# Attention values as fp32 products in four column groups, denominators by one-hot columns

## Chip, cores and metric

One core of a Trainium2 chip runs the kernel. The metric is the device time of one execution in microseconds. Before the change it is 1726.07 us, the median of 3 runs (1725.61 to 1729.82).

## The reference, cut to what matters

A decoder layer on x of shape (4, 512, 512): causal self-attention with 16 heads of 32 and ALiBi slopes, then a quantised linear part, then a mixture of 32 experts of which each token takes 8. The change lies in the attention alone:

```
scores = einsum('bhqd,bhkd->bhqk', q, k) / sqrt(32)
attn = softmax(scores + (bias + causal)[None], axis=-1)
out = einsum('bhqk,bhkd->bhqd', attn, v)
out = out.transpose(0, 2, 1, 3).reshape(B, S, D)
return out @ wo + bo
```

All of it is fp32.

## The kernel before

The program has two parts. `dense_part` goes through the four batches one after the other: attention, output projection, layer norm, two quantised linear layers, second norm, routing to experts. `expert_part` then works off 160 tiles of 128 tokens; it starts when the dense part has ended. Each engine has its own written-out program, and semaphores (`Signal`, whose `at(b, n)` is the count to wait for in batch b) order the engines against each other. Nothing is planned at run time: each engine does its instructions in the order in which they stand.

Products that must be as good as fp32 are made of fp16 halves: a value is a high half plus a remainder, and three products (`three`, L840 on) stand for one.

Attention of a batch runs head by head. `scores_T` (TensorE) makes the scores of a head turned, keys on the partitions: for key tile j the queries from 128 j on, so 512, 384, 256 and 128 columns, 1280 in all, and a mask product of 128 columns on each diagonal block. Two heads have a PSUM region each (three banks). ScalarE (`exponentials`) takes the exponential of a region twice, as fp32 into p32 (L498) and as fp16 into p_hi (L501). VectorE (`remainder`, L750) subtracts them into p_lo. `values` then makes, for each query tile t and each key tile j up to t, three products with the probabilities stationary (128 x 128) and 33 or 32 columns of V moving: 30 a head. The 33rd column of v_hi is one, so the row sums come out beside the values. VectorE (`normalised`) inverts the four row sums of a head (L756) and multiplies (L759) into o32, which has tokens on the partitions.

The order on VectorE in the loop is: normalise head h, remainder of head h+2. ScalarE's fp32 exponential waits for the remainder two heads before, TensorE's values for the remainder of their own head. After the last head TensorE turns o32 by 16 fp32 transposes (L838), ScalarE and VectorE split it into t_hi (L439) and t_lo (L560), and TensorE makes the output projection with Wo (L845 to L847). The loop over pairs of heads is a loop of the engine (`Fori`); so is that over batches 0 to 2, and batch 3 stands behind it.

Beside it GpSimd splits seven experts' weights per batch into halves (L403 to L410), with SyncE loading the next and storing the last. Behind these, in GpSimd's order, stand the powers of the layer norms (L369). VectorE ends a batch with the routing; its second half (`route_rest`, L698 to L710) stands behind the score maxima of the next batch, and uses o32 as a scratch buffer. Q, K and V of the next batch are filled in between the quantised layers (`fill`); V is split there into v_hi (ScalarE, L449) and v_lo (VectorE, L571).

In the prologue one product of four fp32 matrices with 512 moving columns (L977) folds a bias.

## Time and profile before

| | before |
|---|---|
| time, median of 3 runs | 1726.07 us |
| profiled execution | 1724.87 us, span 1723.0 us |
| TensorE busy | 1213.8 us, 70% |
| VectorE busy | 1057.6 us, 61% |
| GpSimd busy | 962.9 us, 56% |
| ScalarE busy | 609.9 us, 35% |
| mean granted TensorE clock | 0.822 |

The span runs from the first to the last instruction of the profiled execution. Busy shares are means over stages that have different limits, so they are read by stretch. PE is TensorE, PEld its weight loads, DVE VectorE, ACT ScalarE, POOL GpSimd, SP SyncE; L750 is line 750 of the kernel before. A releaser ("<-DVE p_lo L750") is what ended an engine's idle time.

### The profile page before, as it was taken

The page shows a single profiled execution, that of the slowest core. Times are in us where ns is not written, and L with a number is a line of the kernel's source. Part 1 is how long each engine was busy: PE and PEld are TensorE (multiplying, and loading weights), DVE is VectorE, ACT ScalarE, POOL GpSimd, SP SyncE. Part 2 cuts the span into 40 slices and gives each one's busy share as a digit, 9 for nine tenths or more (in the row PEclk, how much of TensorE's full clock was granted, in tenths as well). Part 3 has the DMA queues.
Part 4 walks back from the last instruction along what each step waited for, and adds up shares of the span by engine and source line. Part 5 has one row for each costly group of instructions (what it writes and reads, how often), then busy time and mean ns, then how long its engine had stood idle before and what let it go on. Part 6 is the DMA issues. An engine that isn't in the chain of part 4 may idle for free. (4 is left out here: it accounts for less than half of the span.)

```text
span 1723.0 us, 32776 instructions
## 1 busy us (share of the span) xinstructions
PE 1213.8 (70%) x9312; PEld 724.2 (42%) x9321; DVE 1057.6 (61%) x2640; ACT 609.9 (35%) x1074; POOL 962.9 (56%) x671
## 2 busy tenths in 40 slices
PE   0957675558675477745763204999999999999998
PEld 0435443335333254323542202555555555555554
DVE  3379666987777887679957614444444444445443
ACT  2126144054431361431614202433433344434443
POOL 1179435782436853357914463565665665666664
PEclk9975688656896657977566556999999999999999
DMA  7455315551245530256410266887887887877776
GB/s 240 136 187 178 104 38 153 183 183 56 54 75 188 185 131 25 46 133 213 158 38 0 58 123 185 179 201 193 191 212 187 189 211 191 195 160 145 131 142 93
DMA packets 158839, 245.11 MB, mean 142 GB/s; under 512 B 22176, under 2 KB 99040, under 8 KB 158736
## 3 DMA queue, kind: packets, MB, share of 16 engines
q1 hardware_dynamic: 113328, 151.78, 29.4%
q0 software_dynamic: 41104, 84.24, 24.7%
q10 hardware_dynamic: 4352, 8.45, 1.5%
q8 instruction: 22, 0.36, 0.1%
q14 instruction: 33, 0.27, 0.1%
HBM read 142.21 MB, written 90.24 MB: 135 GB/s over the span
## 5 line engine op out<-in xcount | busy, mean ns | idle before, releaser
L1189 POOL DMA_INDIRECT out<-y,idx_s x160 | 254.2, 1589 | 202.6 <-issue 80.4
L1449 PE MATMUL ps<-wbuf,hT 128*128 (+1 forms) x800 | 216.2, 382 | 0.0
L1426 PE MATMUL ps<-wbuf,xT 128*128 x640 | 210.3, 329 | 0.2 <-issue 0.2
L1427 PE MATMUL ps<-wbuf,xT 128*128 x640 | 210.1, 328 | 0.0
L1428 PE MATMUL ps<-wbuf,xT 128*128 x640 | 210.0, 328 | 0.0
L1341 DVE SCALAR_TENSOR_TENSOR h<-th,ps 128x192 f32<-128x192 f32 x160 | 56.5, 353 | 226.6 <-ACT th L1205 226.6
L750 DVE TENSOR_TENSOR p_lo<-p,p_hi 128x1280 f16<-128x1280 f32 x64 | 180.5, 2823 | 23.9 <-ACT p_hi L501 14.8
L1175 POOL DMA_INDIRECT xg<-x_rows,idx_g x160 | 156.9, 981 | 65.7 <-issue 31.7
L1205 ACT ACTIVATE th<-ps 128x192 f32<-128x192 f32 x160 | 52.8, 330 | 310.1 <-PE ps L1428 310.1
L386 POOL DMA_INDIRECT table<-pay,pos x128 | 125.0, 977 | 41.3 <-issue 41.3
L403 POOL TENSOR_TENSOR wst<-fw,wscb 128x1536 f16<-128x1536 f32 x28 | 82.9, 2962 | 86.7 <-DMA split_w<-wst 47.5
L888 PE MATMUL ps<-v_hi,p_hi 128*128 (+1 forms) x640 | 70.4, 192 | 80.0 <-DVE p_lo L750 79.8
L873 PE MATMUL ps<-qop,kop 113*128 (+4 forms) x256 | 96.0, 452 | 31.5 <-DMA qop<-m_row 19.5
L498 ACT ACTIVATE p<-ps 128x1280 f32<-128x1280 f32 x64 | 79.2, 1238 | 107.5 <-DVE p_lo L750 73.0
L1337 DVE COPY xT<-ps 128x1024 f16<-128x1024 f16 x160 | 109.3, 683 | 11.1 <-PE ps L1404 10.7
L1449 PEld LDWEIGHTS ps<-wbuf,hT 128*128 128x128 f16 (+1 forms) x800 | 71.3, 97 | 105.7 <-issue 68.6
L1404 PE MATMUL ps<-eye16b,xg 128*128 128x128 f16 x1280 | 101.0, 223 | 15.8 <-DMA xg<-x_rows,idx_g 6.2
L1222 ACT ACTIVATE y<-ps,gcol 128x512 f32<-128x512 f32 x160 | 109.0, 682 | 2.1 <-PE ps L1449 2.1
L405 POOL TENSOR_TENSOR wst<-fw,wst 128x1536 f16<-128x1536 f32 x28 | 104.0, 3713 | 2.2
L739 DVE TENSOR_REDUCE mx<-ps 128x1024 f32 (+3 forms) x128 | 95.3, 816 | 14.4 <-PE ps L863 14.1
L367 POOL TENSOR_TENSOR ve<-mv,eps 128x4 f32<-128x4 f32 x12 | 2.4, 198 | 174.5 <-DVE mv L550 145.3
L861 PE MATMUL ps<-kop,qop 112*128 (+4 forms) x256 | 72.3, 365 | 37.0 <-DVE counts L686 21.5
(256 smaller groups left out, 2959.0 us busy)
## 6 DMA issues: line engine op xcount, KB each, us to landing
wbuf<-split_w SPq DMA_DIRECT2D x224, 160.0 KB
split_w<-wst SPq DMA_DIRECT2D x28, 768.0 KB, 5.6
split_w<-wst SPq DMA_DIRECT2D x28, 512.0 KB, 3.8
fw<-w SPq DMA_DIRECT2D x28, 384.0 KB, 3.4
fw<-v SPq DMA_DIRECT2D x28, 384.0 KB, 4.4
act<-w SPq DMA_DIRECT2D x28, 256.0 KB, 3.3
act<-w SPq DMA_DIRECT2D x56, 128.0 KB, 3.6
xa<-x_in SPq DMA_DIRECT2D x4, 1024.0 KB, 9.7
```

What stands on the lines that cost most here:

```text
L386: nc.gpsimd.indirect_dma_start(table, bass.IndirectOffsetOnAxis(ap=pos[:, c:c + 1], axis=0), pay[:, c, :], None).then_inc(tb_st.sem, 16)
L405: nc.gpsimd.tensor_tensor(wst13[:, :, 1, :], w13f[:, :, :], wst13[:, :, 0, :], ALU.subtract).then_inc(ew_lo13.sem, 1)
L750: nc.vector.tensor_tensor(p_lo[:, i, :], p32[:, i, :], p_hi[:, i, :], ALU.subtract).then_inc(elo_ok.sem, 1)
L1175: nc.gpsimd.indirect_dma_start(xg[:, i % AHEAD, :], None, x3_rows, bass.IndirectOffsetOnAxis(ap=idx_g[:, i % AHEAD:i % AHEAD + 1], axis=0) ...
L1189: nc.gpsimd.indirect_dma_start(out, bass.IndirectOffsetOnAxis(ap=idx_s[:, r:r + 1], axis=0), y[:, r, :], None, compute_op=ALU.add).then_in ...
L1222: nc.scalar.activation(y[:, r, :], ps[:, Y + r % 2, :], ACT.Copy, scale=gcol[:, r:r + 1]).then_inc(y_ok, 1)
L1337: nc.vector.tensor_copy(xT[:, p, :], ps16[:, XT + p, :]).then_inc(xt_ok, 1)
L1404: n = nc.tensor.transpose(ps16[:, XT + p, k * P:(k + 1) * P], xg[:, q, k * P:(k + 1) * P], eye16[:, :])
L1426: nc.tensor.matmul(o, hi, w_hi, start=(k == 0), stop=False)
L1427: nc.tensor.matmul(o, hi, w_lo, start=False, stop=False)
L1428: n = nc.tensor.matmul(o, lo, w_hi, start=False, stop=(k == KD - 1))
L1449: m = nc.tensor.matmul(ps[:, Y + p, :], l, r, start=(n == 0), stop=(n == 4))
```

## The change

V stays fp32 (v32), and so do the probabilities (p32, now with four buffers). In a value product the 32 columns of V of one head are stationary and the probabilities move, so that the output comes out turned: head dimension on 32 partitions, queries along the columns. Two heads of a pair write two groups of 32 columns of the array (`tile_position`), which pair it is decides which two. The other two groups take the row sums: a stationary 128 x 32 tile `hot` whose column g is one (and those past the fourth), added up over all pairs of the batch in bank 7. After the last pair one reciprocal inverts the bank, four products with a selection matrix `sel` spread the inverses over the partitions, VectorE multiplies, and ScalarE and VectorE split the result as before. The transposes of o32 go away, since it is turned already. ScalarE copies each pair's values from bank 6 into o32; before it does so for the first time in a batch it waits for the routing (`r_pos`). The loops over pairs are written out. The quantised operands xq and wqz, which lay in p_hi and p_lo, now lie in p32; `hot` and `sel` are two more constants to load.

```diff
@@ -77,6 +77,8 @@
         "c_rank": np.tile(np.arange(1, TOPK + 1).astype(np.float32), (P, 1)),
         "c_pad_pos": (E * REGION + np.arange(KT)[None, :] * P + i[:, None]).astype(np.int32),
         "c_pad_pay": np.stack([TOK + (np.arange(KT)[None, :] * P + i[:, None]) % PADS, np.zeros((P, KT))], 2).astype(np.int32),
+        "c_hot": np.tile(((np.arange(32)[None, :] == np.arange(HG)[:, None]) | (np.arange(32)[None, :] >= HG)).astype(np.float32)[None], (P, 1, 1)),
+        "c_sel": np.stack([(i[:, None] == (32 * ((i[None, :] // 32 + 2) % 4) + g)).astype(np.float32) for g in range(HG)], 1),
         "c_tile": np.stack([i, i + P], 1).astype(np.float32),
     }
...
@@ -149,12 +151,11 @@
         t_hi, t_lo = sb("t_hi", [P, KD, S], F16), sb("t_lo", [P, KD, S], F16)
         qk_hi, qk_lo = sb("qk_hi", [P, 8, S], F16), sb("qk_lo", [P, 8, S], F16)
         qop, kop = sb("qop", [P, H, S], F16), sb("kop", [P, H, S], F16)
-        v_hi = sb("v_hi", [P, NT, H, HD + 1], F16)
-        v_lo = sb("v_lo", [P, NT, H, HD], F16)
+        v32 = sb("v32", [P, NT, D], F32)
         mx = sb("mx", [P, NT, H], F32)
         m_row = sb("m_row", [H // 2, 2, S], F16)
-        p32, p_hi, p_lo = sb("p32", [P, 2, PCOLS], F32), sb("p_hi", [P, 2, PCOLS], F16), sb("p_lo", [P, 2, PCOLS], F16)
-        rden = sb("rden", [P, 2, NT], F32)
+        p32 = sb("p32", [P, 4, PCOLS], F32)
+        rden, hot, sel = sb("rden", [P, S], F32), sb("hot", [P, HG, HD], F32), sb("sel", [P, HG, P], F32)
         o32 = sb("o32", [P, NT, D], F32)
         stats, mv, ve, rstd = sb("stats", [P, NT, 6], F32), sb("mv", [P, NT, 2], F32), sb("ve", [P, NT], F32), sb("rstd", [P, NT], F32)
@@ -165,8 +166,8 @@
         amax, sq = sb("amax", [P, 2, KD], F32), sb("sq", [P, 6, KD], F32)
         dg = sb("dg", [P, 2, KD, P], F32)
         rowmax, rscale, rinv = sb("rowmax", [P, 2, 4], F32), sb("rscale", [P, 2, 4], F32), sb("rinv", [P, 2, 4], F32)
-        half_of = lambda a: a[:, :, :].rearrange("p a c -> p (a c)")[:, 0:KD * D].rearrange("p (t c) -> p t c", t=KD).bitcast(BF16)
-        xq, wqz = half_of(p_hi), half_of(p_lo)
+        half_of = lambda n: p32[:, :, :].rearrange("p a c -> p (a c)")[:, n * D * 2:(n + 1) * D * 2].bitcast(BF16).rearrange("p (t c) -> p t c", t=KD)
+        xq, wqz = half_of(1), half_of(2)
         wst = sb("wst", [P, WC + W2C], F16)
         wqT, xqT = (wst[:, n * KD * D:(n + 1) * KD * D].rearrange("p (t c) -> p t c", t=KD).bitcast(BF16) for n in range(2))
         wscb = sb("wscb", [P, D], F32)
...
@@ -271,6 +273,8 @@
                 sp.dma_start(dst[:, :].bitcast(src.dtype), src).then_inc(s_const.sem, 16)
             sp.dma_start(rank[:, :], rank_c).then_inc(s_const.sem, 16)
             sp.dma_start(pay[:, :, :], pad_pay_c).then_inc(s_const.sem, 16)
+            sp.dma_start(hot[:, :, :], hot_c).then_inc(s_const.sem, 16)
+            sp.dma_start(sel[:, :, :], sel_c).then_inc(s_const.sem, 16)
             sp.dma_start(qop[3 * HD:4 * HD, :, :], q_rows_c).then_inc(s_const.sem, 16)
             sp.dma_start(kop[3 * HD:4 * HD, :, :], k_rows_c.unsqueeze(1).to_broadcast([HD, H, S])).then_inc(s_const.sem, 16)
             for n in range(2, 4):
...
@@ -446,7 +449,7 @@
                         nc.scalar.activation(qk_hi[:, n, :], bank[FILL[n % 2]], ACT.Identity, bias=b_qk[:, n:n + 1], scale=1.0).then_inc(qk_hi_ok.sem, 1)
                     else:
                         act_e.wait_ge(v_mm.sem, v_mm.at(b, n - 8 + 1))
-                        nc.scalar.copy(v_hi[:, n - 8, :, 0:HD], bank[FILL[n % 2]].rearrange("p (h d) -> p h d", h=H)).then_inc(v_hi_ok.sem, 1)
+                        nc.scalar.copy(v32[:, n - 8, :], bank[FILL[n % 2]]).then_inc(v_ok.sem, 1)

             def quantise(b, lin, more):
...
@@ -489,22 +492,31 @@
             maxima_rows(0)

             def batch(b, more):
-                def exponentials(b, hp, first):
+                def exponentials(b, hp):
                     for i in range(2):
-                        if not first:
-                            act_e.wait_ge(elo_ok.sem, elo_ok.at(b, i - 1) + 2 * hp)
-                        act_e.wait_ge(st_mm.sem, st_mm.at(b, i + 1) + 2 * hp)
+                        h = 2 * hp + i
+                        act_e.wait_ge(st_mm.sem, st_mm.at(b, h + 1))
+                        if hp > 1:
+                            act_e.wait_ge(pv_mm.sem, pv_mm.at(b, hp - 1))
                         src = ps[:, 3 * i:3 * i + 3, :].rearrange("p a c -> p (a c)")[:, 0:PCOLS]
-                        nc.scalar.activation(p32[:, i, :], src, ACT.Exp, scale=float(SCALE)).then_inc(e32_ok.sem, 1)
-                        if not first:
-                            act_e.wait_ge(pv_mm.sem, pv_mm.at(b, i - 1) + 2 * hp)
-                        nc.scalar.activation(p_hi[:, i, :], src, ACT.Exp, scale=float(SCALE)).then_inc(ehi_ok.sem, 1)
-                exponentials(b, 0, True)
-                with act_e.Fori(1, PAIRS) as hp:
-                    exponentials(b, hp, False)
-                halves_hi(b, 0, (0, 1, 2, 3), t_mm, t_hi_ok)
+                        nc.scalar.activation(p32[:, h % 4, :], src, ACT.Exp, scale=float(SCALE)).then_inc(e_ok.sem, 1)
+
+                def outputs(b, hp):
+                    g, r = hp // 2, 64 * (hp % 2)
+                    act_e.wait_ge(pv_mm.sem, pv_mm.at(b, hp + 1))
+                    nc.scalar.copy(o32[r:r + 64, g, :], bank[6][r:r + 64, :]).then_inc(o_ok.sem, 1)
+
+                exponentials(b, 0)
+                act_e.wait_ge(r_pos.sem, r_pos.at(b, 0))
+                for hp in range(1, PAIRS):
+                    exponentials(b, hp)
+                    outputs(b, hp - 1)
+                outputs(b, PAIRS - 1)
+                for g in range(HG):
+                    act_e.wait_ge(norm_ok.sem, norm_ok.at(b, g + 1))
+                    nc.scalar.copy(t_hi[:, g, :], o32[:, g, :]).then_inc(t_hi_ok.sem, 1)
                 if more:
-                    halves_hi(b + 1, 0, (4, 5, 6, 7), ta_mm, ta_hi_ok)
+                    halves_hi(b + 1, (4, 5, 6, 7), ta_mm, ta_hi_ok)
                 act_e.wait_ge(ew13_st.sem, ew13_st.at(b, EB))
                 act_e.wait_ge(ew2_st.sem, ew2_st.at(b, EB))
                 for lin in range(2):
...
@@ -566,10 +578,6 @@
                         dve.wait_ge(qk_hi_ok.sem, qk_hi_ok.at(b, n + 1))
                         nc.vector.scalar_tensor_tensor(out=qk_lo[:, n, :], in0=bank[FILL[n % 2]], scalar=b_qk[:, n:n + 1],
                                                        in1=qk_hi[:, n, :], op0=ALU.add, op1=ALU.subtract).then_inc(qk_lo_ok.sem, 1)
-                    else:
-                        dve.wait_ge(v_hi_ok.sem, v_hi_ok.at(b, n - 8 + 1))
-                        nc.vector.tensor_tensor(v_lo[:, n - 8, :, :], bank[FILL[n % 2]].rearrange("p (h d) -> p h d", h=H),
-                                                v_hi[:, n - 8, :, 0:HD], ALU.subtract).then_inc(v_lo_ok.sem, 1)

             def scales(b, lin, more):
...
@@ -742,33 +750,15 @@
             all_maxima(0)

             def batch(b, more):
-                def remainder(b, h, i, first=False):
-
-                    if not first:
-                        dve.wait_ge(pv_mm.sem, pv_mm.at(b, -1) + h)
-                    dve.wait_ge(ehi_ok.sem, ehi_ok.at(b, 1) + h)
-                    nc.vector.tensor_tensor(p_lo[:, i, :], p32[:, i, :], p_hi[:, i, :], ALU.subtract).then_inc(elo_ok.sem, 1)
-
-                def normalised(b, hp, i):
-
-                    dve.wait_ge(pv_mm.sem, pv_mm.at(b, i + 1) + 2 * hp)
-                    o = bank[6 + i][:, 0:NT * (HD + 1)].rearrange("p (t c) -> p t c", t=NT)
-                    nc.vector.reciprocal(rden[:, i, :], o[:, :, HD]).then_inc(rec_ok.sem, 1)
-                    dve.wait_ge(rec_ok.sem, rec_ok.at(b, i + 1) + 2 * hp)
-                    dst = o32[:, :, :].rearrange("p t (g i d) -> p t g i d", i=2, d=HD)[:, :, bass.ds(hp, 1), i, :].rearrange("p t a d -> p t (a d)")
-                    nc.vector.tensor_tensor(dst, o[:, :, 0:HD],
-                                            rden[:, i, :].unsqueeze(2).to_broadcast([P, NT, HD]), ALU.mult).then_inc(norm_ok.sem, 1)
-
-                remainder(b, 0, 0, True)
-                remainder(b, 1, 1, True)
-                with dve.Fori(0, PAIRS - 1) as hp:
-                    normalised(b, hp, 0)
-                    remainder(b, 2 * hp + 2, 0)
-                    normalised(b, hp, 1)
-                    remainder(b, 2 * hp + 3, 1)
-                normalised(b, PAIRS - 1, 0)
-                normalised(b, PAIRS - 1, 1)
-                halves_lo(b, 0, (0, 1, 2, 3), t_hi_ok, t_lo_ok)
+                dve.wait_ge(pv_mm.sem, pv_mm.at(b, PAIRS))
+                nc.vector.reciprocal(rden[:, :], bank[7]).then_inc(den_ok.sem, 1)
+                dve.wait_ge(o_ok.sem, o_ok.at(b, PAIRS))
+                for g in range(HG):
+                    dve.wait_ge(sel_mm.sem, sel_mm.at(b, g + 1))
+                    nc.vector.tensor_tensor(o32[:, g, :], o32[:, g, :], bank[g], ALU.mult).then_inc(norm_ok.sem, 1)
+                for g in range(HG):
+                    dve.wait_ge(t_hi_ok.sem, t_hi_ok.at(b, g + 1))
+                    nc.vector.tensor_tensor(t_lo[:, g, :], o32[:, g, :], t_hi[:, g, :], ALU.subtract).then_inc(t_lo_ok.sem, 1)
                 if more:
                     dve.wait_ge(xa_ld.sem, xa_ld.at(b + 1, 1))
                     layer_norm(b + 1, 0, xa, xa, lna, xa_ok)
...
@@ -863,31 +853,34 @@
                             n = nc.tensor.matmul(o[:, t * P:(t + 1) * P], eyeb[:, :], mask_qk[:, :], start=False, stop=True)
                     n.then_inc(s_mm.sem, 1)

-            def scores_T(b, h, i, first=False):
-
-                if not first:
-                    pe.wait_ge(ehi_ok.sem, ehi_ok.at(b, -1) + h)
+            def scores_T(b, h):
+
+                if h > 1:
+                    pe.wait_ge(e_ok.sem, e_ok.at(b, h - 1))
                 for j in range(NT):
                     bk_, c = divmod(POFF[j], 512)
-                    o = ps[:, 3 * i + bk_, c:c + S - j * P]
-                    nc.tensor.matmul(o, one_head(kop, KM, h, j * P, (j + 1) * P), one_head(qop, KM, h, j * P, S), start=True, stop=False)
+                    o = ps[:, 3 * (h % 2) + bk_, c:c + S - j * P]
+                    nc.tensor.matmul(o, kop[0:KM, h, j * P:(j + 1) * P], qop[0:KM, h, j * P:S], start=True, stop=False)
                     n = nc.tensor.matmul(o[:, 0:P], eyeb[:, :], mask_kq[:, :], start=False, stop=True)
                 n.then_inc(st_mm.sem, 1)

-            def values(b, h, i, first=False):
-
-                pe.wait_ge(elo_ok.sem, elo_ok.at(b, 1) + h)
-                if not first:
-                    pe.wait_ge(norm_ok.sem, norm_ok.at(b, -1) + h)
-                for t in range(NT):
-                    o = bank[6 + i][:, t * (HD + 1):(t + 1) * (HD + 1)]
-                    for j in range(t + 1):
-                        c = POFF[j] + (t - j) * P
-                        vh = v_hi[:, j, bass.ds(h, 1), :].rearrange("p a c -> p (a c)")
-                        vl = v_lo[:, j, bass.ds(h, 1), :].rearrange("p a c -> p (a c)")
-                        nc.tensor.matmul(o, p_hi[:, i, c:c + P], vh, start=(j == 0), stop=False)
-                        nc.tensor.matmul(o[:, 0:HD], p_hi[:, i, c:c + P], vl, start=False, stop=False)
-                        n = nc.tensor.matmul(o, p_lo[:, i, c:c + P], vh, start=False, stop=(j == t))
+            def values(b, hp):
+
+                g, half_ = hp // 2, hp % 2
+                pe.wait_ge(e_ok.sem, e_ok.at(b, 2 * hp + 2))
+                if hp > 1:
+                    pe.wait_ge(o_ok.sem, o_ok.at(b, hp - 1))
+                for j in range(NT):
+                    for i in range(2):
+                        h, r = 2 * hp + i, 64 * half_ + 32 * i
+                        p = p32[:, h % 4, POFF[j]:POFF[j] + S - j * P]
+                        nc.tensor.matmul(bank[6][r:r + 32, j * P:S], v32[:, j, HD * h:HD * (h + 1)], p,
+                                         start=(j == 0), stop=(j == NT - 1), tile_position=(0, r))
+                    for i in range(2):
+                        h, r = 2 * hp + i, 64 * (1 - half_) + 32 * i
+                        p = p32[:, h % 4, POFF[j]:POFF[j] + S - j * P]
+                        n = nc.tensor.matmul(bank[7][r:r + 32, j * P:S], hot[:, g, :], p,
+                                             start=(g == 0 and j == 0), stop=(g == HG - 1 and j == NT - 1), tile_position=(0, r))
                 n.then_inc(pv_mm.sem, 1)

             def normed_columns(b):
...
@@ -999,20 +992,17 @@

             def batch(b, more):
                 pe.wait_ge(m_ld.sem, m_ld.at(b, 2))
-                scores_T(b, 0, 0, True)
-                scores_T(b, 1, 1, True)
-
-                for h in range(2):
-                    scores_T(b, h + 2, h)
-                    values(b, h, h, True)
-                with pe.Fori(1, PAIRS - 1) as hp:
-                    for i in range(2):
-                        scores_T(b, 2 * hp + i + 2, i)
-                        values(b, 2 * hp + i, i)
-                for i in range(2):
-                    values(b, H - 2 + i, i)
-                pe.wait_ge(norm_ok.sem, norm_ok.at(b, H))
-                transposes(o32, (0, 1, 2, 3), t_mm.sem)
+                scores_T(b, 0)
+                scores_T(b, 1)
+                for hp in range(PAIRS):
+                    if hp < PAIRS - 1:
+                        scores_T(b, 2 * hp + 2)
+                        scores_T(b, 2 * hp + 3)
+                    values(b, hp)
+                pe.wait_ge(den_ok.sem, den_ok.at(b, 1))
+                for g in range(HG):
+                    nc.tensor.matmul(bank[g], sel[:, g, :], rden[:, :], start=True, stop=True).then_inc(sel_mm.sem, 1)
+                pe.wait_ge(o_ok.sem, o_ok.at(b, PAIRS))
                 pe.wait_ge(t_lo_ok.sem, t_lo_ok.at(b, 4))
                 for t in range(NT):
                     three(bank[4 + t], tiles(t_hi, t), tiles(t_lo, t), cols(w_hi[:, 3]), cols(w_lo[:, 3])).then_inc(wo_mm.sem, 1)
```

## Rows read from the trace of the kernel before

**Rows 1.** Chain of waits, in time order: start us, length us, what.
```profile
990.44 5.75 DMA wbuf<-split_w
```

**Rows 2.** Busy time in stretches, two attention stages: us, busy (count), PEclk, DMA.
```profile
115.00:179.00 64.00, 44.21 (x609) 30.77 (x610) 56.55 (x48) 39.04 (x32) 60.41 (x18) 0.55 0.52 177
340.00:411.00 71.00, 44.04 (x611) 31.33 (x612) 61.23 (x63) 38.59 (x32) 51.79 (x16) 0.52 0.46 159
```

**Rows 3.** Groups by line, to 1100 us: busy us, mean ns, idle before.
```profile
L750 DVE TENSOR_TENSOR p_lo<-p,p_hi 128x1280 f16<-128x1280 f32 x64 | 180.5, 2823 | 23.9 <-ACT p_hi L501 14.8 <-issue 9.1
...
L498 ACT ACTIVATE p<-ps 128x1280 f32<-128x1280 f32 x64 | 79.2, 1238 | 107.5 <-DVE p_lo L750 73.0 <-PE ps L874 34.4
...
L560 DVE TENSOR_TENSOR t_lo<-ps,t_hi 128x512 f16<-128x512 f32 x48 | 32.0, 688 | 18.2 <-ACT t_hi L439 18.0
...
L759 DVE TENSOR_TENSOR o<-ps,rden 128x128 f32 (+1 forms) x64 | 18.7, 292 | 8.5
...
L756 DVE RECIPROCAL rden<-ps 128x4 f32<-128x4 f32 x64 | 11.0, 172 | 3.3 <-PE ps L890 3.3
```

**Rows 4.** Timeline of TensorE around line 977: start us, length us, engine, line.
```profile
44.05 5.49 PE L977 MATMUL ps<-x,dg 128*128 128x512 f32 x8 [4.14 <-DVE dg L727]
49.38 0.38 PE L845 MATMUL ps<-t_hi,w_hi 128*128 128x512 f16 x1
```

**Rows 5.** Line 977, two short stretches: ns min/median/max, first and last start.
```profile
L977 PE MATMUL ps<-x,dg x2: 1057/1124/1190, 44.1 to 45.0; 128*128 128x512 f32 x2
...
L977 PE MATMUL ps<-x,dg x2: 1057/1057/1057, 45.9 to 46.7; 128*128 128x512 f32 x2
```

**Rows 6.** Timeline of TensorE at the ends of three attention stages.
```profile
177.93 0.19 PE L889 MATMUL ps<-v_lo,p_hi 128*128 128x32 f16 x1
177.96 0.19 PE L890 MATMUL ps<-v_hi,p_lo 128*128 128x33 f16 x1
...
183.84 0.61 PE L845 MATMUL ps<-w_hi,t_hi 128*128 128x512 f16 x1 [1.40 <-DVE t_lo L560]
...
409.62 0.19 PE L890 MATMUL ps<-v_hi,p_lo 128*128 128x33 f16 x1
...
867.99 0.19 PE L890 MATMUL ps<-v_hi,p_lo 128*128 128x33 f16 x1
```

**Rows 7.** Timeline of TensorE: first scores, and score maxima at full clock.
```profile
115.10 0.61 PE L873 MATMUL ps<-qop,kop 113*128 113x512 f16 x1 [6.20 <-DMA qop<-m_row]
...
331.39 0.38 PE L861 MATMUL ps<-kop,qop 112*128 x1 [0.67 <-DVE mx L739]
331.61 0.22 PE L863 MATMUL ps<-mask_qk,eyeb 128*128 128x128 bf16 x1
```

**Rows 8.** Timeline of ScalarE: the first exponential.
```profile
116.81 1.24 ACT L498 ACTIVATE p<-ps 128x1280 f32<-128x1280 f32 x1 [7.28 <-PE ps L874]
```

**Rows 9.** Timeline of VectorE at the end of two routings.
```profile
347.70 4.29 DVE L707 CAST pay<-tokf 128x4 int32<-128x4 f32 x8
...
356.30 2.46 DVE L750 TENSOR_TENSOR p_lo<-p,p_hi 128x1280 f16<-128x1280 f32 x1 [4.10 <-issue]
...
811.32 4.29 DVE L707 CAST pay<-tokf 128x4 int32<-128x4 f32 x8
```

**Rows 10.** Timeline of GpSimd: the weight split beside the first attention stage.
```profile
89.34 2.75 POOL L403 TENSOR_TENSOR wst<-fw,wscb 128x1536 f16<-128x1536 f32 x1 [33.86 <-DMA fw<-v]
...
102.35 2.75 POOL L403 TENSOR_TENSOR wst<-fw,wscb 128x1536 f16<-128x1536 f32 x1 [3.05 <-DMA split_w<-wst]
...
181.87 2.12 POOL L410 TENSOR_TENSOR wst<-act,wst 128x1024 f16<-128x1024 f32 x1
```

**Rows 11.** Timeline of SyncE's queue, TensorE and VectorE: constants, and V's last remainders.
```profile
11.71 0.43 SPq L273 DMA_DIRECT2D pay<-c_pad_pay  x1
...
82.03 0.39 PE L861 MATMUL ps<-kop,qop 112*128 112x512 f16 x1 [1.41 <-DVE v_lo L571]
...
283.27 0.68 DVE L571 TENSOR_TENSOR v_lo<-ps,v_hi 128x512 f16<-128x512 f32 x1
```

40 lines of the change are left out of this document (20 added, 20 removed).

## The prediction

> **What bounds the kernel now.** First the chain of waits, to see how far back it reaches: its first long piece starts at 990.44 us [rows 1], where the expert part fetches its weights. So what lies before (the dense part, with all four attention stages) shifts the end one for one, and the 733 us behind it are not touched by the change. Then the busy time by stage. In the first two attention stretches (four such, 64 to 71 us each) VectorE is busy 57 of 64 and 61 of 71 us, TensorE 44 of each, and TensorE's granted clock averages 0.55 and 0.52 of full speed, so it spends much of the stage at the lower of its two levels, 1.2 and 2.4 GHz [rows 2]. The groups by line say what VectorE does there: 64 remainders of 2823 ns, 180.5 us in all, beside 64 exponentials of 1238 ns on ScalarE, made twice a head (fp32 and fp16) [rows 3]. ScalarE alone waits 73 us for that remainder [rows 3]; the loop is VectorE's.
>
> **What falls away.** The remainder (180.5 us), the second exponential, the per-head reciprocal (172 ns) and its multiply leave the loop. None of it can be counted as gain: the next engine has its own floor, and that is TensorE, whose value products change kind.
>
> **The price of an fp32 product.** The trace of before has no product in column groups. It has ordinary fp32 ones: the four of L977 with 512 moving columns appear as eight weight loads and eight products, so each fp32 product runs as two halves, one behind the other. They take 44.05 to 49.38 us; the early ones last 1.06 us or more and start 0.87 us apart (44.1, 45.0, 45.9, then 46.7) [rows 4, 5]; from about 47.6 the last four fill what is left, some 0.445 us each. That is the same half at 1.2 and at 2.4 GHz; the level rose while TensorE worked without a break.
> A pair of heads now needs, for each of four key tiles, two value products and two denominator products of 512, 384, 256 and 128 columns. 1280 columns are 2.5 times 512; times four streams and two halves makes 20 halves of 512. One after the other that is 20 x 0.445 = 8.9 us a pair at 2.4 GHz (17.4 at 1.2); with all four column groups at once 2.2 (4.35). These are the two ends.
> Which is it? I take the middle, worked out from order: the two halves of one product share a column group and can't overlap, products start in order (each row of TensorE in [rows 4 to 7] starts behind the one before), so the second half of one runs beside the first half of the next, and four products take four half-lengths and not two. That is 4.45 us a pair at 2.4 GHz. *The Trainium skill, "TensorE: Matmul & The Clock Gate", Part 3, says that products in different column groups overlap within nanoseconds, and also that products start and end strictly in order; the first sentence alone gives the rival of 2.2 us, both together my middle value. No row of before shows column groups.*
> I add 0.3 us a pair for filling and draining between ordinary and grouped products: a product of 33 columns lasts 0.19 us where the next starts 0.03 later [rows 6], and it happens twice a pair. From nothing to 0.6.
>
> **Scores.** Unchanged, 1280 columns and four masks of 128 a head: 1792. At full clock 512 columns take 0.22 us [rows 7], so 0.77 a head, 1.5 a pair, and 3.0 at 1.2 GHz. So the loop's period is 1.5 + 4.45 + 0.3 = 6.25 us on TensorE, against ScalarE's two exponentials and one copy (2 x 1.24 [rows 3], and about 0.6 for 512 columns after 1.24 for 1280: 3.1), and TensorE becomes the bound.
>
> **Stage by stage, to the last value product.**
> First batch: scores start at 115.10, the first exponential at 116.81 [rows 7, 8]; exponentials 0 and 1 end near 118.05 and 119.5, scores of heads 2 and 3 wait for them and end near 121.2 (1.5 a head at the low level). Then eight values (35.6), six pairs of scores (9.0), eight transitions (2.4), 1.0 for a start at the low level: 169.2. Before it was 178.15 [rows 6]. Gain 9.0.
> Second batch: ScalarE now waits, after the first two exponentials, until VectorE's routing of the previous batch has read o32 (a new wait, r_pos). Its last copies run from 347.70 for 4.29 us [rows 9], so exponential 2 starts at 352.1. Behind it on ScalarE stand all other exponentials and the output copies; TensorE can do scores 0 to 3 and the first values meanwhile and then waits for them. In the kernel before, VectorE's own remainder could start only at 356.30 [rows 9], so the wait costs nothing against before, but caps the gain. From 353.5: six pairs of scores 9.0, seven values 31.2, transitions 2.1, and 2.0 for restarting at the low level after some 6 us of waiting (four halves at 0.87 for 0.445, [rows 4, 5]): 397.8, against 409.81 [rows 6]. Gain 12.0. The third batch repeats the second.
> Fourth batch: the copies end at 815.6 [rows 9], without the 4 us pause of VectorE's loop jump; end at 861.4. Before, 868.2 [rows 6]. Gain 6.8.
>
> **The tail.** Before, from the last value product to the first output projection: 178.15 to 183.84, 5.7 us [rows 6], with 16 turns, four copies, four remainders. Now: one reciprocal of 512 columns, four fp32 products with 512 columns (4 x 0.89), a multiply behind each, four copies, four remainders behind the last multiply. VectorE on 512 columns costs 688 ns, on 128 292 ns: 1.03 ns a column and 160 fixed [rows 3]. The reciprocal is only seen on 4 columns, at 172 ns, so at most some 3 ns a column, 1.7 us for 512; a plain pass would be 0.7. I take 1.0, nearer to the plain pass, as it runs on the same engine. Sum 1.2 + 3.6 + 0.2 + 0.7 + 2.5 + 0.2 = 8.4, so 2.7 more a batch (3.4 with the long reciprocal, 6 with the four products at 1.2 GHz).
>
> **GpSimd as the next cover.** Its split of the expert weights ends at 184 in the first batch, stretched while VectorE worked beside it; at its early round of 13.0 us (10.0 work) it would end at 89.34 + 6 x 13.0 + 10 = 177.3 [rows 10]. The next batch's layer norm asks it for a power only behind that. With remainders done at 177.6 and statistics 3 us later it is free in time. A faster loop would meet it.
>
> **The rest.** Two constants more in SyncE's queue (320 KB) stand ahead of two weight matrices and the table's fill, 0.43 us of issue each [rows 11] and some load: about 1.3 in all, between 0.9 and 2.5. V needs no remainder: 0.8 of the 1.41 us that TensorE waits at 82.03, and 0.6 in front of VectorE's second norm at 283.27, three times [rows 11]: together 2.6. The other V remainders fall into waits. The loops written out make the batch bodies longer; a pause of 4.1 us stands behind VectorE's jump [rows 9]. On TensorE and ScalarE it lies beside the wait for the maxima row (6.20 at 115.10, [rows 7]) and costs nothing; uncovered it would be up to 12.
>
> **Sum.** 9.0 + 12.0 + 12.0 + 6.8 = 39.8, less 4 x 2.7 = 10.8, plus 2.6 - 1.3: 30.3 us. The profiled execution took 1724.87 (span 1723.0), 1.2 under the median of 1726.07, so 1694.6 there and 1696 beside the median.
>
> **Rivals.**
> A second (B): all four column groups run at once, 2.2 us a pair. Each us of values is worth 8 + 7 + 7 + 7 = 29 us, so 2.25 less is 65 more gain, but then the first batch runs into GpSimd: 177.3, plus some 6 for the power and eight passes of VectorE (688 ns, less for normalising), is 183, where the projection alone would end near 172; 11 are given back: 1642. For it: four groups are named in turn. Against it: two halves per product.
> The other side (C): column groups do not overlap, fp32 products run one by one. 8.9 us a pair, 4.45 x 29 = 129 more: 1825. It decides from 4.45 + 30.3/29 = 5.5 us a pair: below, the kernel is faster, above, slower. For it: the halves in [rows 4, 5] never overlap, and nothing in this trace shows two products side by side.
> The clock (D): grouped products leave the level at 1.2 GHz. For it: the loop now runs at 0.52 to 0.55. Against: the fp32 products of [rows 4, 5] raised it, and the new loop has no long pauses. With overlap by two, +123 for values, +36 scores, +14 tail, less 7 already counted: 1862. With overlap by four about 1735.
>
> **Chances.** Mine 0.40, B 0.18, C 0.24, D 0.18 (two thirds of it slow by far). Within 0.3% (5 us, about what a measurement of this kernel can tell) lies little of any: 0.05. Faster 0.59 (mine, B, a sliver of D), slower 0.36. My case's own range is 1675 to 1720 (transitions 0 to 0.6, reciprocal 0.7 to 1.7, lapses of the clock). The full range takes in most of B and C: 1632 to 1840.
>
> **What would show it.** Value and denominator products of a pair take 4.5 us with two in flight; 2.2 or 8.9 give B or C at once. TensorE's clock in the attention stage near 1.0, its busy share near full. The last value product of the first batch near 169, of the second near 398. ScalarE idle before exponential 2 up to the routing's end. The reciprocal near 1 us. I am wrong in the main thing if a pair's products take over 5.5 us, and wrong in the cover if GpSimd's split ends the wait in the first batch.

## The result, and the profile after

The changed kernel takes 1655.93 us (median; 1648.46 to 1665.37), the kernel before 1727.94 beside it: a ratio of 0.9587, 95% interval 0.9531 to 0.9642. That is 72 us less, where 30 were forecast. The profiled execution took 1648.46 us, so in the two traces the spans differ by 76.4 us, and the account below is made on those.

The page's first part (busy time and instructions of each engine), after:

```profile
span 1646.6 us, 29604 instructions
PE 1193.6 (72%) x8392; PEld 673.7 (41%) x8393; DVE 855.4 (52%) x2452; ACT 550.5 (33%) x1042; POOL 911.4 (55%) x670
```

The first two attention stages, from the first scores to the last value product, busy time by engine, granted clock and DMA share:

```profile
112.00:146.20 34.20, 34.05 (x384) 18.10 (x384) 0.00 (x0) 23.11 (x23) 22.33 (x10) 0.92 0.62 206
328.00:361.80 33.80, 33.31 (x380) 17.53 (x378) 8.46 (x15) 22.86 (x23) 24.02 (x10) 0.93 0.65 221
```

Beside [rows 2]: VectorE, busy 57 us of 64, now does nothing in the first loop; TensorE is busy nearly throughout, at a granted clock of 0.92 for 0.55 (0.50 up to 116 us, 1.00 from 118 on); the stage takes 34 us.

TensorE's timeline, one pair's value (L877) and denominator (L882) products. An entry with x2 is one half of each of two products:

```profile
117.92 0.62 PE L877 MATMUL ps<-p,v 128*32 128x512 f32 x2
117.94 0.62 PE L882 MATMUL ps<-p,hot 128*32 128x512 f32 x2
118.38 0.60 PE L877 MATMUL ps<-p,v 128*32 128x512 f32 x2
118.39 0.60 PE L882 MATMUL ps<-p,hot 128*32 128x512 f32 x2
...
120.22 0.39 PE L863 MATMUL ps<-qop,kop 113*128 113x512 f16 x1
```

The first halves of the four products start within 0.02 us of each other, the second halves some 0.45 us later, also together. From 117.92 to the next scores at 120.22 is 2.3 us a pair, the changeover included; the pairs follow every 3.97 us. That is the price of rival B, not the 4.45 us of the prediction.

VectorE's timeline behind the loop, first batch, then second:

```profile
146.32 3.36 DVE L754 RECIPROCAL rden<-ps 128x512 f32<-128x512 f32 x1 [37.46 <-PE ps L882]
...
154.08 4.61 DVE L761 TENSOR_TENSOR t_lo<-o,t_hi 128x512 f16<-128x512 f32 x4
...
184.30 1.91 DVE L566 TENSOR_SCALAR xa<-xa,mv,rstd 128x512 f32<-128x512 f32 x4 [22.81 <-POOL rstd L372]
...
202.06 0.17 DVE L601 TENSOR_SCALAR sq<-amax 128x8 f32<-128x8 f32 x1
...
361.89 3.36 DVE L754 RECIPROCAL rden<-ps 128x512 f32<-128x512 f32 x1 [25.19 <-PE ps L882]
...
371.34 2.49 DVE L761 TENSOR_TENSOR t_lo<-o,t_hi 128x512 f16<-128x512 f32 x4
...
385.48 1.92 DVE L566 TENSOR_SCALAR xa<-xa,mv,rstd 128x512 f32<-128x512 f32 x4 [8.85 <-POOL rstd L372]
```

The reciprocal takes 3.36 us. The four remainders t_lo take 4.61 us in one batch and 2.49 in the next. And VectorE then sits idle, 22.81 and 8.85 us (8.85 again in the third batch), until GpSimd delivers the norm's power (rstd). GpSimd's timeline says why it is late:

```profile
180.89 2.12 POOL L413 TENSOR_TENSOR wst<-act,wst 128x1024 f16<-128x1024 f32 x1
182.96 0.20 POOL L370 TENSOR_TENSOR ve<-mv,eps 128x4 f32<-128x4 f32 x1
183.24 1.02 POOL L372 TENSOR_TENSOR rstd<-ve,neg_half 128x4 f32<-128x4 f32 x1
```

The power stands behind the last pass of the weight split, which ends at 183.01, where the loop was done at 146. Before, the loop ended at 178.15 in that batch and the split at 183.99 ([rows 6, 10]), and in the others the loop outlasted the split.

The chain of waits reaches back to the expert part, as before:

```profile
906.44 6.05 DMA wbuf<-split_w
```

Against 990.44 in [rows 1]: the dense part is 84.0 us shorter. From there to the end of the span it is 740.2 us, where it was 732.6.

**Where the time went, batch by batch.** Three points of each batch can be read in both traces: the first exponential, the end of the last value product, and the first pass on VectorE that needs both absolute maxima (L601, sq<-amax: "the scales" below; 202.06 above, 210.42 before).

| us won (+) or lost (-) | batch 0 | 1 | 2 | 3 | sum | forecast |
|---|---|---|---|---|---|---|
| ahead of the first exponential | 2.9 | 5.4 | 5.8 | 2.2 | 16.4 | 1.3 |
| loop, to the last value product | 29.0 | 34.2 | 33.3 | 23.9 | 120.4 | 39.8 |
| tail, from there to the scales | -23.5 | -8.9 | -9.0 | -10.7 | -52.2 | -10.8 |

Together 84.6; behind the last scales 8.2 are lost again, nearly all in the expert part. So the loop gave three times what I forecast, and the tail took back five times what I forecast.

### The profile page after: what moved, and what is told of

The parts are those of the page before. It is cut to its first block and busy times, and to the rows that moved or that the text cites. A ratio compares the mean times of both kernels' runs of the same rounds, so it can differ in the third digit from the quotient of the medians.

```text
span 1646.6 us, 29604 instructions
## 1 busy us (share of the span) xinstructions
PE 1193.6 (72%) x8392; PEld 673.7 (41%) x8393; DVE 855.4 (52%) x2452; ACT 550.5 (33%) x1042; POOL 911.4 (55%) x670
## 5 line engine op out<-in xcount | busy, mean ns | idle before, releaser
L406 POOL TENSOR_TENSOR wst<-fw,wscb 128x1536 f16<-128x1536 f32 x28 | 77.1, 2754 | 117.6 <-DMA split_w<-wst 77.5
L1394 PEld LDWEIGHTS ps<-eye16b,xg 128*128 128x128 f16 x1280 | 74.0, 99 | 53.9 <-issue 52.7
L851 PE MATMUL ps<-kop,qop 112*128 (+4 forms) x256 | 65.9, 339 | 31.8 <-DVE mx L747 18.0
L408 POOL TENSOR_TENSOR wst<-fw,wst 128x1536 f16<-128x1536 f32 x28 | 87.7, 3132 | 2.2
L1207 ACT COPY hT<-ps 128x384 f16<-128x384 f16 x160 | 75.8, 474 | 21.4 <-PE ps L1427 21.3
L1418 PEld LDWEIGHTS ps<-wbuf,xT 128*128 128x128 f16 x640 | 63.2, 99 | 42.5 <-issue 1.9
L1201 ACT CAST hs<-h 128x192 f16<-128x192 f32 x160 | 56.2, 351 | 71.2 <-DVE h L1334 71.2
```

The lines of the kernel that those rows point to most:

```text
L408: nc.gpsimd.tensor_tensor(wst13[:, :, 1, :], w13f[:, :, :], wst13[:, :, 0, :], ALU.subtract).then_inc(ew_lo13.sem, 1)
L1394: n = nc.tensor.transpose(ps16[:, XT + p, k * P:(k + 1) * P], xg[:, q, k * P:(k + 1) * P], eye16[:, :])
L1418: n = nc.tensor.matmul(o, lo, w_hi, start=False, stop=(k == KD - 1))
```

## Experiments

All start from the changed kernel and leave its computation whole. "The changed kernel" stands at 1655.93. The kernel before took 1728.06 us beside e_runs, e_two, e_rec2 and e_pow, 1724.68 beside e_rec2p, e_hist and e_all, and 1725.63 beside the last three, so some 3 us between these groups are not the edits'.

**e_runs: the same products in another order.** The four key tiles of one column group in a row.

```diff
-                for j in range(NT):
-                    for i in range(2):
+                for i in range(2):
+                    for j in range(NT):
```

> The same 16 grouped products of a pair in another order: the four key tiles of one column group in a row, then the next group's four. Theory (products overlap only with neighbours in another column group): side by side only at the three places where the group changes, so a pair's products take about 8.5 us for 2.2, the loop's period goes from 4.0 to about 10.2 us, some 45 to 50 us more in each attention stage, less the 22.8 + 8.9 + 8.9 us that VectorE now waits for GpSimd's power: about 1800 us. Rival (each column group works through its own products however far ahead they stand): a pair still takes 2.2 us and the time stays within 8 us of 1656.

1762.10 us (1760.18 to 1764.02), ratio to before 1.020 (1.017 to 1.023): about 2% slower than the kernel before the change. TensorE's timeline, one pair:

```profile
143.71 3.44 PE L877 MATMUL ps<-p,v 128*32 128x512 f32 x13
146.78 0.62 PE L883 MATMUL ps<-p,hot 128*32 128x512 f32 x1
146.99 0.49 PE L877 MATMUL ps<-p,v 128*32 128x256 f32 x2
147.23 0.59 PE L883 MATMUL ps<-p,hot 128*32 128x512 f32 x1
147.31 0.27 PE L877 MATMUL ps<-p,v 128*32 128x128 f32 x1
...
150.58 0.39 PE L863 MATMUL ps<-qop,kop 113*128 113x512 f16 x1
```

A pair takes 6.87 us (143.71 to 150.58), three times as long with the same products. Mostly one half runs at a time. But the first denominator half starts at 146.78, ahead of three value halves (two from 146.99 on, one at 147.31) that stand before it in the program. So TensorE does start a product out of order here, in a column group that is free (the description of the kernel before, by which each engine does its instructions in the order in which they stand, does not hold for these starts). It reaches ahead about as far as the last two products of a run (four halves), and does so at each of the three group changes. The four halves have 256, 256, 128 and 128 columns, 0.67 us at 0.445 for 512 columns ([rows 4, 5]); 8.9 less three times that is 6.9. The theory's 8.5 left this out, and so its 1800 missed. The rival (each group works through its own products however far off) falls.

**e_two: only two groups in use.** Denominators in the same group as the head's values, the selecting rows moved along.

```diff
-                        h, r = 2 * hp + i, 64 * (1 - half_) + 32 * i
+                        h, r = 2 * hp + i, 64 * half_ + 32 * i
```

> A head's denominators go through the same column group as its values (the one-hot rows of the selecting product moved with them), so only two of the four groups are in use at a time. Theory (one product at a time in each group, groups side by side): a pair's products take 4.45 us, which is the price that the prediction gave to four groups; period about 6.2 us, 15 to 18 us more a stage; GpSimd's cover takes back 18 + 9 + 9 of it, so about +28: 1680 to 1690 us, near the 1696 that was predicted. Rival (a group can hold two products at once): 2.2 us a pair and 1656. Rival (no overlap with two groups): 8.9 us a pair and about 1800.

1700.67 us (1697.35 to 1704.15), ratio 0.984 (0.9817 to 0.9863). TensorE's timeline:

```profile
130.66 1.05 PE L877 MATMUL ps<-p,v 128*32 128x512 f32 x4
131.54 1.03 PE L882 MATMUL ps<-p,hot 128*32 128x512 f32 x4
...
135.09 0.39 PE L863 MATMUL ps<-qop,kop 113*128 113x512 f16 x1
```

The next two products start 0.88 us behind the first two, which is two half-lengths: one half at a time in each group, two groups side by side, 4.43 us a pair. This is the price that the prediction gave to four groups, and the kernel that has it lands at 1701, beside the 1696 predicted. The theory's 1680 to 1690 was too low. The cover (GpSimd's split, behind which a shorter loop only waits) gave back less than assumed: the tails of batches 0 to 2 are 10.3, 1.8 and 1.8 us shorter than in the changed kernel, not 18, 9 and 9. And ScalarE's wait for the routing in batches 1 to 3 grew from 2.88, 3.36 and 5.64 us to 8.56, 5.74 and 11.04. From 4.43 to 6.87 us a pair the time rises by 61.4 us, 25 for each us a pair; on a line through these two points the 1728 of before are met at 5.5 us a pair, where the prediction put the break-even.

**e_rec2: the reciprocal made twice.**

```diff
+                nc.vector.reciprocal(p32[:, 0, 0:S], bank[7])
                 nc.vector.reciprocal(rden[:, :], bank[7]).then_inc(den_ok.sem, 1)
```

> The reciprocal of the 512 denominator columns is made twice (the first result is thrown away), so each attention tail is 3.36 us longer. Theory (GpSimd's split ends the stage in the first three batches): the norm of the next batch's input starts at the same time as before in batches 0 to 2, and only the fourth batch gets longer: +3.4 us, inside the spread of 1648 to 1665; the traces decide. Rival (the tail is on the path in every batch): +13.4 us, 1669.

1666.59 us (1661.83 to 1669.07): 10.7 more, nearer to the rival, though its ratio's interval still touches that of the changed kernel. But the trace says something else. In batch 0 the scales come at 201.75, as without it: there GpSimd does cover. In batch 1, VectorE:

```profile
375.03 10.21 DVE L762 TENSOR_TENSOR t_lo<-o,t_hi 128x512 f16<-128x512 f32 x4
...
389.45 1.92 DVE L566 TENSOR_SCALAR xa<-xa,mv,rstd 128x512 f32<-128x512 f32 x4 [1.41 <-POOL rstd L372]
```

The 3.3 us pushed the four remainders out of a gap in GpSimd's work into its next round, and they took 10.21 us where they had taken 2.49; the output projection stands behind them, and the scales came 9.3 us later (412.48 for 403.23). New theory: t_lo has both operands in SBUF here; before ([rows 3], L560) one was in PSUM, and all 48 such passes took 679 to 693 ns. The pass from SBUF is held up while GpSimd runs.

**e_rec2p: the same, with the normalised values left in PSUM.**

```diff
-                    nc.vector.tensor_tensor(o32[:, g, :], o32[:, g, :], bank[g], ALU.mult).then_inc(norm_ok.sem, 1)
+                    nc.vector.tensor_tensor(bank[g], o32[:, g, :], bank[g], ALU.mult).then_inc(norm_ok.sem, 1)
...
-                    nc.vector.tensor_tensor(t_lo[:, g, :], o32[:, g, :], t_hi[:, g, :], ALU.subtract).then_inc(t_lo_ok.sem, 1)
+                    nc.vector.tensor_tensor(t_lo[:, g, :], bank[g], t_hi[:, g, :], ALU.subtract).then_inc(t_lo_ok.sem, 1)
```

> The kernel with the reciprocal made twice, and the normalised values left in PSUM (the multiply writes into its bank, the fp16 copy and the remainder read that), so that the remainder t_lo no longer has both its operands in SBUF. With the doubled reciprocal alone the batches 1 and 2 became 9 us longer each, and in both the four t_lo took 10 to 11 us where the changed kernel took 2.5. Theory (VectorE's pass over two SBUF operands is held up whenever GpSimd is in a round of its split, and that is the price): t_lo 2.5 us in all four batches, the scales of batches 1 and 2 at 403 and 605 us as with one reciprocal, time 1648 to 1656. Rival (the longer reciprocal itself is on the path): stays at 1664 to 1669.

1650.60 us (1645.58 to 1654.36), 16 less than e_rec2 (10.4 between the two traces), with both reciprocals still in. The line's group (ns of one pass: least, median, most), e_rec2 and then e_rec2p:

```profile
L762 DVE TENSOR_TENSOR t_lo<-o,t_hi x16: 683/2490/3571, 159.7 to 807.4; 128x512 f16<-128x512 f32 x16
```

```profile
L762 DVE TENSOR_TENSOR t_lo<-ps,t_hi x16: 676/680/684, 162.9 to 796.4; 128x512 f16<-128x512 f32 x16
```

That settles t_lo: same pass, same columns, same GpSimd beside it; from PSUM none of the 16 is held up. The traces with the pass from SBUF say the same: in six of them (changed kernel, e_runs, e_two, e_rec2, e_pow, e_hist), of 96 passes each that lasted over 0.7 us began while GpSimd was in one of its own, and those that began with GpSimd idle took 0.68 us. One part of the expectation missed: the scales of batches 1 and 2 came at 409.55 and 612.87, not 403 and 605. In batch 1 ScalarE waited for the routing,

```profile
341.04 2.37 ACT L502 ACTIVATE p<-ps 128x1280 f32<-128x1280 f32 x2 [10.19 <-DVE pay L715]
```

10.19 us, where it was 2.88 in the changed kernel. The routing's last copies (L715, 128 x 4 elements, eight of them) took 5.26 us, having met GpSimd's round; in the changed kernel, started 2.3 us earlier, all eight passed in 0.66, and in the kernel before in 4.29 [rows 9]. It is the same hold-up.

**e_pow: GpSimd's power moved into the middle of the last round.**

```diff
-                with pool.Fori(0, EB) as n:
...
-                if more:
-                    ln_scale(b + 1, 0, lna)
+                with pool.Fori(0, EB - 1) as n:
+                    split(n)
+                split(EB - 1, (lambda: ln_scale(b + 1, 0, lna)) if more else None)
```

> GpSimd's power for the next batch's input norm is moved from behind the last round of its weight split to the middle of that round. Theory (the split binds twice: through the order of the powers, and through the load of fw, which needs the split's buffer and lands 6 us behind it): VectorE's 22.8, 8.9 and 8.9 us of waiting go, but the next wait is fw's load at 190.1 in the first batch, so only some 6 us a batch come back: about -18, 1638 us. Rival (only the order of the powers binds): all 40 us come back, 1616. Rival (the idle time costs nothing): 1656.

1655.47 us (1648.05 to 1661.80): nothing came back. The theory's 1638 missed; the time is that of the last rival. VectorE, first batch:

```profile
174.85 8.07 DVE L570 TENSOR_SCALAR xa<-xa,mv,rstd 128x512 f32<-128x512 f32 x4 [3.17 <-POOL rstd L372]
...
199.54 0.17 DVE L605 TENSOR_SCALAR sq<-amax 128x8 f32<-128x8 f32 x1
```

The norm that waits for the power starts 9.5 us earlier, but it now runs beside the split and takes 8.07 us for 1.91; and fw (the first quantised layer's weight), whose load needs the split's buffer, is transposed from 189.15, for 190.07. The scales come 2.5, 1.3 and 1.1 us earlier in batches 0 to 2. The idle time of 22.8, 8.9 and 8.9 us was no reserve: the end of the split holds the stage in three ways, by the order of the powers, by fw's buffer and by what VectorE loses beside it.

**e_hist: the split itself shortened.** The high halves are stored as soon as they are made, so the next round needn't wait for the whole store.

```diff
+                sp.wait_ge(ew_hi.sem, ew_hi.at(b, 1) + 2 * n)
+                sp.dma_start(halves13[:, :, 0, :], wst13[:, :, 0, :]).then_inc(ew13h_st.sem, 16)
                 sp.wait_ge(ew_lo13.sem, ew_lo13.at(b, 1) + n)
...
-                sp.dma_start(split_w[e][:, 0:WC], wst[:, 0:WC]).then_inc(ew13_st.sem, 16)
+                sp.dma_start(halves13[:, :, 1, :], wst13[:, :, 1, :]).then_inc(ew13_st.sem, 16)
```

> GpSimd's weight split stores the high halves of w1 and v1 as soon as they are made and not together with the low halves, so the next round no longer waits some 3 us for that store. Nothing in the attention stage is touched. Theory (the end of the split sets the stage's end in batches 0 to 2: the activation scales come 19.05 us behind it each time): rounds of 10.5 to 11 us for 13, split ends 12 to 18 us earlier, batch 0 gains that, batches 1 and 2 some 9 us until VectorE's tail takes over: about -25 to -34, 1622 to 1631 us. Rival (the split's end is not what counts): within the spread of 1648 to 1665. Rival (smaller pieces make the stores slower): rounds no shorter, time the same or up.

1630.01 us (1628.36 to 1633.16), 26 less, with nothing of the attention touched; between the two traces it is 20.1, of which 15.5 in the dense part. GpSimd, the last two rounds of the first batch, and VectorE's scales:

```profile
150.12 2.75 POOL L410 TENSOR_TENSOR wst<-fw,wscb 128x1536 f16<-128x1536 f32 x1 [1.56 <-DMA fw<-v]
...
161.10 3.07 POOL L410 TENSOR_TENSOR wst<-fw,wscb 128x1536 f16<-128x1536 f32 x1 [0.68 <-DMA fw<-v]
```

```profile
191.35 0.17 DVE L607 TENSOR_SCALAR sq<-amax 128x8 f32<-128x8 f32 x1
```

A round takes 11 us for 13, the split ends at 171.73 and not 183.01, and the scales come 10.7 us earlier, 19.6 behind its end (19.05 in the changed kernel). In batch 1 the split ends at 361.46, and VectorE's wait for the power is down to 1.41 us: there the tail ends last. The tails of the four batches are 11.8, 4.8, 4.6 and 6.1 us shorter, so GpSimd's cover was real. But the loops of batches 1 to 3 are 2.9, 3.7 and 1.2 us longer: in batches 1 and 2 the routing's copies met GpSimd's round (4.3 us for 0.66), and ScalarE waited 1.7 and 2.2 us longer for them. So batches 1 and 2, from which the theory had some 9 us each, lost 3 us together, up to the scales.

**e_all, e_chunk: what is left of the tail.** e_all adds to e_hist the normalised values in PSUM, fw's load ahead of the last store, and r_pos waited for before the first output copy only:

```diff
                 exponentials(b, 0)
-                act_e.wait_ge(r_pos.sem, r_pos.at(b, 0))
                 for hp in range(1, PAIRS):
                     exponentials(b, hp)
+                    if hp == 1:
+                        act_e.wait_ge(r_pos.sem, r_pos.at(b, 0))
```

> The early store, the normalised values in PSUM, fw's load issued ahead of the last round's second store, and ScalarE's wait for the routing moved from before the second pair's exponentials to before the first output copy (the thing that really overwrites the routing's scratch), all with one reciprocal. Theory: beyond the early store alone, 2.9 us in batches 1 and 2 and 5.6 in batch 3 from the moved wait, 2 to 3.5 us of contention in batches 0 and 3, up to 4 us a batch from fw: about 1600 to 1615 us. Rival (GpSimd's split still ends last in every batch): no more than the early store alone gave.

1617.00 us (1611.27 to 1629.66): 13 less than e_hist, 2 above the expected range; three edits at once, and their shares were not measured one by one. The fourth batch's loop, 37.3 us in the changed kernel with its 5.64 us of waiting for the routing, takes 32.5. e_chunk adds the reciprocal in four pieces, so that the selecting products of one run beside the next:

```diff
-                nc.vector.reciprocal(rden[:, :], bank[7]).then_inc(den_ok.sem, 1)
+                for t in range(NT):
+                    nc.vector.reciprocal(rden[:, t * P:(t + 1) * P], bank[7][:, t * P:(t + 1) * P]).then_inc(den_ok.sem, 1)
```

> The version with the early store, with the reciprocal made in four pieces of 128 columns, each followed by its own four selecting products, so that TensorE no longer waits for all 512 columns. Theory (with the split's end moved forward, VectorE's tail ends last in batches 1 to 3): the last multiply ends about 7.0 us behind the last value product in place of 9.5; batch 0 still ends with the split; -7 to -8 us against that version: about 1609. Rival (the split or the load of fw still ends last everywhere): 1617 as before.

1611.32 us (1610.36 to 1611.77), ratio 0.9333 (0.9313 to 0.9353): the fastest, 45 us below the changed kernel. Against e_all the times alone do not decide (e_all's interval is 0.9346 to 0.9414, two of its six runs took 1611 and 1612 us); the traces do. VectorE, second batch:

```profile
351.25 3.39 DVE L763 RECIPROCAL rden<-ps 128x128 f32<-128x128 f32 x4 [24.32 <-PE ps L891]
355.46 2.49 DVE L767 TENSOR_TENSOR ps<-o,ps 128x512 f32<-128x512 f32 x4 [0.83 <-PE ps L1014]
```

Four pieces cost what one did (3.39 for 3.36), and the last multiply ends 6.8 us behind the last value product, where it had been 9.6 in e_all. Not all of that is overlap. TensorE's selecting products, changed kernel, batches 0 and 1, then e_chunk, batch 1:

```profile
149.73 3.70 PE L1004 MATMUL ps<-rden,sel 128*128 128x512 f32 x8 [3.49 <-DVE rden L754]
365.30 5.40 PE L1004 MATMUL ps<-rden,sel 128*128 128x512 f32 x8 [3.49 <-DVE rden L754]
```

```profile
352.26 3.84 PE L1014 MATMUL ps<-rden,sel 128*128 128x128 f32 x32 [1.09 <-DVE rden L763]
```

Behind 3.49 us of waiting for the reciprocal they took about 5.4 us in batches 1 to 3 of the changed kernel and in all four of e_all, at a granted clock of 0.82 from the last value product to the last multiply (only the first batch of the changed kernel kept 1.00). In e_chunk TensorE waits 1.09 us, the clock stays at 1.00, and they take 3.84. With the clock at 1.00 the last multiply of the changed kernel ends 7.9 us behind the last value product, otherwise 9.6, so some 1.7 of the 2.8 us are the clock.

**e_lna, e_best: VectorE's idle time put to use.** The next batch's input norm moved to the start of the batch, and its power on GpSimd between the fifth and the sixth round, on e_all (e_lna) and on e_chunk (e_best).

```diff
+                if more:
+                    dve.wait_ge(xa_ld.sem, xa_ld.at(b + 1, 1))
+                    layer_norm(b + 1, 0, xa, xa, lna, xa_ok)
                 dve.wait_ge(pv_mm.sem, pv_mm.at(b, PAIRS))
...
-                if more:
-                    dve.wait_ge(xa_ld.sem, xa_ld.at(b + 1, 1))
-                    layer_norm(b + 1, 0, xa, xa, lna, xa_ok)
```

> The version with the early store, with the next batch's input norm on VectorE moved from behind the attention to the start of the batch (its power on GpSimd between the fifth and the sixth round of the split). VectorE is idle there. Theory: 2.5 us of statistics, 0.5 of their sums, 1.4 of waiting for the power and 1.9 of the norm leave the tail, 6.3 us in batches 1 and 2, some 8 in batch 0 where the norm's power no longer stands behind the split: -20, about 1597. Rival (beside GpSimd's rounds the norm's four passes take 2 to 3 us each, as they did when only the power was moved, and either the reciprocal or the split is late for it): 1610 to 1620.

> Both together. Theory: about 1590 us, the two savings add, since they lie one behind the other on VectorE. Rival: the smaller one vanishes because the split then ends last again (its end is near 172, 362, 563 us): 1597.

1629.49 us (1627.72 to 1638.79) and 1622.39 (1616.02 to 1624.64): 12 and 11 slower than without the move. The rival of e_lna is right in its mechanism, not in its 1610 to 1620; of e_best both forecasts missed. VectorE, first batch of e_lna:

```profile
150.22 8.69 DVE L577 TENSOR_SCALAR xa<-xa,mv,rstd 128x512 f32<-128x512 f32 x4 [36.66 <-POOL rstd L377]
158.83 3.35 DVE L768 RECIPROCAL rden<-ps 128x512 f32<-128x512 f32 x1
```

The norm is held up by the split (8.69 us for 1.91) and stands in front of the reciprocal, which starts at 158.83 where the last value product ended at 150.12. In batch 1 it is done just in time (357.90 for 358.80), yet the tail is only 1.5 us shorter than in e_all: VectorE's first-residual adds, no longer behind the norm, wait 1.8 to 1.9 us for each of TensorE's output projections.

## Why the prediction was wrong, point by point

**The bound: right.** The dense part shifts the end (84.0 us shorter, 76.4 at the end), and VectorE's remainder was the loop's floor; without it TensorE is busy nearly throughout.

**The price of an fp32 product: wrong, and the main miss.** The step that failed is that products start in order, "so the second half of one runs beside the first half of the next, and four products take four half-lengths and not two". What stands ahead of it, that the two halves of one product share a column group and can't overlap, holds: a group does one half at a time (e_two). What fails is the order: a second half that waits for its group does not hold up the first half of a product in another group. So four halves run at once, about 2.2 us a pair for 4.45; the changeover is about 0.2 where I took 0.3, and the period 3.97 where I had 6.25. Over 8 + 7 + 7 + 7 pairs the 2.25 us are 65. The trace could not show it, as nothing in [rows 4 to 7] had a free column group beside a busy one; I closed that gap with a rule of order where I should have given both ends the same weight.
*The Trainium skill, "TensorE: Matmul & The Clock Gate", Part 3, states that products overlap across tiles within nanoseconds and that they start and end strictly in program order. The first agrees with the starts 0.02 us apart; the second does not hold in e_runs, where a denominator half starts at 146.78, ahead of value halves at 146.99 and 147.31 that stand before it.*

**The loop, stage by stage: too low, for more than that price.** In the second batch it gained 34.2 us, not 12.0. Of the 22.2 between, 15.8 are seven pairs at 2.25 us. 4.2 are the routing: I let exponential 2 wait 9.8 us behind exponential 0, as the routing of [rows 9] ended; it waited 5.6, since the small copies fell into a gap in GpSimd's work. And 2.0 were for a restart at the low clock, which did not show: from 334 us on, behind the wait, the granted clock is 1.00.

**The tail: right in kind, mis-sized.** From the last product to the first projection I had 8.4 us, against 5.7 before; it is 12.6 in the first batch (146.24 to 158.84) and 12.2 in the second. The reciprocal was the worst term: 1.0 taken, 1.7 as upper end, 3.36 measured, 6.6 ns a column. Four columns at 172 ns [rows 3] said nothing of the slope, and "nearer to the plain pass, as it runs on the same engine" was no ground. The remainders were priced by L560's 688 ns, but that row reads PSUM and the new line SBUF. And in batches 1 to 3 the selecting products ran in part at the low clock, 5.4 us for the 3.6 of the sum, which the prediction had named as a possible extra.
*The Trainium skill, "VectorE: DVE Perf Modes", "First, the fixed hardware budget", says that a reciprocal is an iterative divide with a repeat count of 8. The slope agrees in direction: 3357 ns for 512 columns against 688 for a plain pass, about five times.*

**GpSimd's cover: wrong in the sum, right as a rival.** By my price the split was free in time; by rival B's it binds, which B said, but in the first batch only, where it binds in three. My early round of 13.0 was the short one: the first batch's split started 1.7 us later, two of its rounds took 13.7 and 15.8, and it ended at 183.01, not 177.3. B's price was right, but that its 1642 lies near 1656 is in part luck. Its 84 us were 105 from the loop, 22 back in the tail and 1 elsewhere; the dense part is indeed 84.0 us shorter, but by 120 from the loop, 52 back in the tail and 16 from ahead of the first exponentials, and the expert part takes 7.6 more.

**Rivals C and D: excluded.** The clock is 0.92 and not 0.5. Serial products would have made the change a loss, and e_runs shows that this depends on the order of the loop alone.

**What I did not see: GpSimd's hold on VectorE.** Ahead of the first exponentials 16.4 us were won where I had 1.3. One example of it, the routing's multiply of the gates, before and after:

```profile
301.99 2.65 DVE L679 TENSOR_TENSOR gate<-gate,r 128x128 f32<-128x128 f32 x1
```

```profile
292.78 0.29 DVE L687 TENSOR_TENSOR gate<-gate,r 128x128 f32<-128x128 f32 x1
```

The same pass on the same operands: before, it began just after GpSimd's first round (301.75); after, 0.1 us ahead of it (292.89). Such gains and losses are matters of phase, that is of where GpSimd stands in a round when VectorE arrives. How much of the 16.4 comes from it I have not worked out, and the first batch's 2.9 need not be the change's at all: that point came at 113.63 in e_rec2 and at 117.63 in e_rec2p, whose programs are the same up to there. Nor does it explain the run-to-run range of the changed kernel, 17 us: e_chunk, whose remainder is out of reach of the hold-up and whose routing is no longer waited for at once, has a range of 1.4, but e_all shares both and has 18. That range stays open.

**Right numbers for the wrong kernel.** e_two, which has my price, came within 5 us of my 1696; but its terms differ from mine in the same way, a shorter loop against a longer tail, so part of that closeness is errors that cancel.

**Open.** The expert part, whose code is untouched, takes 740.2 us from the first weight load in the changed kernel and 732.6 in the one before; 736.6 in e_rec2 and 733.0 in e_chunk, which keeps the change. I have not found what sets it, and take none of it as the change's.

## What to carry to other kernels

Where a trace has no row for the new operation, keep both ends of its price alive and ask which resource each sub-step holds, not only which comes first in the program; and write loops over column groups so that neighbours in the program lie in different groups, which was worth 106 us here (e_runs to the changed kernel). When a loop gets shorter, the next cover is whatever ran hidden beside it: check every queue that ends near the old end, its buffers and its order, and shorten that work itself, as moving its consumer bought nothing (e_pow) and shortening it 20 us in the traces and 26 in the medians (e_hist). Idle time beside a busy neighbour is not free time: e_lna filled it and lost 12 us.
